# Attention over the 32 nearest keys: the weights' mask, sums and reciprocals on GpSimd for seven of eight tiles, the residual behind the first selection round

### What is the reference?

```python
diff = k_windows - q_h[:, :, None, :]
dist = jnp.sqrt((diff * diff * m_h).sum(axis=-1) + 1e-08)
dist = jnp.where(mask[None], dist, jnp.inf)
neg_d, loc = jax.lax.top_k(-dist, K)          # K = 32 of WINDOW = 64
infl = jnp.exp(-topd)
infl = infl / (infl.sum(axis=-1, keepdims=True) + 1e-08)
neighbor_v = v_h[batch_ix, top_idx]
context = jnp.einsum('btk,btkd->btd', infl, neighbor_v)
...
context = context + gate * 0.1 * heb_ctx
outs.append(q_h * context)
...
return out_sparse.reshape(Bb, Tt, NH * HD) @ decoder    # added to x
```

### What does the change do?

For tiles 0 to 6, GpSimd compares the selected values with the threshold, multiplies by exp(-dist), adds the 80 columns of each group in seven folding additions, adds 1e-8 and takes the power -1. Tile 7 keeps its weights on VectorE, with counters of its own. In `select`, the residual of tile j-2 stands behind the first of the four rounds in place of ahead of them.

```diff
 def windows_pool(pool, more):
+    def chosen(j):
+        pool.wait_ge(A["rep"], (4 * j + 4) * GROUPS)
+        pool.tensor_scalar(taken[:, :, :], work[:, j % 2], 0.5 * TAKEN, None, ALU.is_le).then_inc(A["tkn"], 1)
+        pool.wait_ge(A["tkn"], j + 1)
+        pool.wait_ge(A["infl"], j + 1)
+        pool.tensor_tensor(wsel[:, j % 2], taken[:, :, :], infl[:, j % 2], ALU.mult).then_inc(A["wsel"], 1)
+
+    def summed(j):
+        pool.wait_ge(A["wsel"], j + 1)
+        pool.tensor_tensor(fold[:, :, 0:40], wsel[:, j % 2, :, 0:40], wsel[:, j % 2, :, 40:80],
+                           ALU.add).then_inc(A["wsum"], 1)
+        # FOLDS = [(0, 20, 20), (0, 10, 10), (0, 5, 5), (0, 3, 2), (0, 2, 1), (0, 1, 1)]
+        for i, (to, other_, size) in enumerate(FOLDS):
+            pool.wait_ge(A["wsum"], SUM_STEPS * j + i + 1)
+            pool.tensor_tensor(fold[:, :, to:to + size], fold[:, :, to:to + size],
+                               fold[:, :, other_:other_ + size], ALU.add).then_inc(A["wsum"], 1)
+        pool.wait_ge(A["wsum"], SUM_STEPS * j + len(FOLDS) + 1)
+        pool.tensor_scalar(wsum[:, j % 2, :, None], fold[:, :, 0:1], 1e-8, None, ALU.add).then_inc(A["wsum"], 1)
+        pool.wait_ge(A["wsum"], SUM_STEPS * (j + 1))
+        pool.tensor_tensor(wrec[:, j % 2], wsum[:, j % 2], minus_one.to_broadcast([P, GROUPS]),
+                           ALU.pow).then_inc(A["wrec"], 1)
+
     def normalise(j):
-        pool.wait_ge(A["wsum"], 3 * j + 3)
+        if j < NT - 1:
+            pool.wait_ge(A["wrec"], j + 1)
+        else:
+            pool.wait_ge(A["lrec"], 1)
...
     for j in range(NT):
         if more and j == NT - 2:
             squares_pool(pool)
+        if j < NT - 1:
+            chosen(j)
+            summed(j)
         normalise(j)
...
 def select(j):
         dve.wait_ge(A["near"], 2 * (j + 1))
+        if j >= 2:
+            dve.wait_ge(A["tkn"], j - 1)
         for k in range(4):
+            if k == 1 and j >= 2:
+                residual(j - 2)
             src = near if k == 0 else work
...
-    def weights(j):
-        dve.wait_ge(A["rep"], (4 * j + 4) * GROUPS)
-        dve.wait_ge(A["infl"], j + 1)
-        if j >= 2:
-            dve.wait_ge(A["wn"], j - 1)
+    def last_weights():
+        j = NT - 1
+        dve.wait_ge(A["rep"], 4 * NT * GROUPS)
+        dve.wait_ge(A["infl"], NT)
+        dve.wait_ge(A["wn"], NT - 2)
...
     for j in range(NT):
         if 1 <= j < NT - 1:
             nearness(j + 1)
-        if j >= 2:
-            residual(j - 2)
         select(j)
...
         if j >= 1:
             gather(j - 1)
-        weights(j)
+        if j == NT - 1:
+            last_weights()
```

More of the change, by code:

```diff
@@ L217, in norm_tensor @@
                     ins.then_inc(ln_t, 1)
-        eps_tiles = sb("eps", [P, 5])
-        ln_eps, rms_eps, dist_eps, one, minus_half = (eps_tiles[:, i:i + 1] for i in range(5))
+        eps_tiles = sb("eps", [P, 6])
+        ln_eps, rms_eps, dist_eps, one, minus_half, minus_one = (eps_tiles[:, i:i + 1] for i in range(6))
         actx = ExitStack()
@@ L285, in program @@
         wn = asb("wn", [P, 2, GROUPS, WIDE])
+        taken = asb("taken", [P, GROUPS, KEYS])
+        fold = asb("fold", [P, GROUPS, KEYS // 2])
+        FOLDS = [(0, 20, 20), (0, 10, 10), (0, 5, 5), (0, 3, 2), (0, 2, 1), (0, 1, 1)]
+        SUM_STEPS = 1 + len(FOLDS) + 1
         wsum = asb("wsum", [P, 2, GROUPS])
@@ L292, in program @@
             hebb hebbc qp q qq vp v vt vtok vd vw sum sig h1p h1 modp mod spl m mqq nrm kT kn qn hebp nsq norm gated gateT
-            hebd qblk nblk d2p near dist max rep infl wsel wsum wn wTp wT ctx g out res
+            hebd qblk nblk d2p near dist max rep infl tkn wsel wsum wrec lsel lsum lrec wn wTp wT ctx g out res
         """.split()}
@@ L662, in weights @@
                                          infl[:, j % 2].rearrange("p a b -> p (a b)"), ALU.is_le,
[L663 to L669, removed]
+                                         ALU.mult).then_inc(A["lsel"], 1)
+                dve.wait_ge(A["lsel"], 1)
+                dve.tensor_reduce(wsum[:, j % 2], wsel[:, j % 2], AX, ALU.add).then_inc(A["lsum"], 1)
+                dve.wait_ge(A["lsum"], 1)
+                dve.tensor_scalar(wsum[:, j % 2], wsum[:, j % 2], 1e-8, None, ALU.add).then_inc(A["lsum"], 1)
+                dve.wait_ge(A["lsum"], 2)
+                dve.reciprocal(wrec[:, j % 2], wsum[:, j % 2]).then_inc(A["lrec"], 1)
             def gather(j):
@@ L1841, in _ @@
             pool.wait_ge(filled, len(pads))
-            for i, e in enumerate((LN_EPS, RMS_EPS, 1e-8, 1.0, -0.5)):
+            for i, e in enumerate((LN_EPS, RMS_EPS, 1e-8, 1.0, -0.5, -1.0)):
                 pool.memset(eps_tiles[:, i:i + 1], e)
```

### What did one profiled run look like?

How to read it: one execution, slowest core, us unless ns; L and a number is a source line. 1 busy time by engine, 2 the same in 40 slices (tenths; PEclk the granted TensorE clock), 3 DMA queues, 4 the chain that set the end, 5 groups by cost and what they waited for, 6 DMA issues and landing times.

```text
span 3960.6 us, 67966 instructions
## 1 busy us (share of the span) xinstructions
PE 3276.8 (83%) x24402; PEld 1895.5 (48%) x24402; DVE 2859.1 (72%) x8303; ACT 1944.0 (49%) x3667; POOL 850.0 (21%) x685
## 2 busy tenths in 40 slices
PE   4676766388898898987999999999579798898986
PEld 3665656122225243255776767777322225234255
DVE  4978888688885867624786867777689884876822
ACT  2322332068784765842333333333158674774842
POOL 2222222110110201001554545445210110200001
PEclk7777777699999999998999999999689999999998
DMA  3010110200010000000000000000200000010000
GB/s 62 1 33 0 33 33 1 62 17 20 1 32 6 15 23 1 2 1 33 1 1 1 1 1 1 1 1 1 62 17 15 7 30 8 5 32 1 2 1 22
DMA packets 65618, 58.12 MB, mean 15 GB/s; under 512 B 15040, under 2 KB 49152, under 8 KB 65280
## 3 DMA queue, kind: packets, MB, share of 16 engines
q1 hardware_dynamic: 65280, 53.78, 5.1%
HBM read 41.03 MB, written 12.19 MB: 13 GB/s over the span
## 4 chain that ended last, share of the span: by engine, by line
PE 57%; DVE 25%; ACT 6%; issue 5%; SPq 2%; DMA 2%; PEld 1%; POOL 1%; PEldq 0%; DVEq 0%; another core or an unknown queue 0%; ACTq 0%; POOLq 0%
DVE mpart L1182 10%; PE ps L1249 8%; PE ps L1610 6%; PE ps L1366 6%; PE ps L1377 5%; PE ps L1638 5%; PE ps L1237 5%; PE ps L1167 5%; DVE work L652 4%; DVE best L649 3%; PE ps L1624 3%; PE ps L1521 3%; ACT probs L1351 2%; PE ps L561 2%; PE ps L1525 1%
## 5 line engine op out<-in xcount | busy, mean ns | idle before, releaser
L1182 DVE TENSOR_REDUCE mpart<-ps 128x1 f32<-128x512 f32 x2048 | 1256.5, 679 | 193.1 <-PE ps L1167 180.0
L1351 ACT ACTIVATE probs<-ps 128x512 f32<-128x512 f32 x2048 | 1112.6, 597 | 442.5 <-PE ps L1237 397.7
L1249 PE MATMUL ps<-probs,v_aug 128*32 128x256 f32 x8192 | 667.8, 399 | 21.0 <-ACT attT L1343 11.6
L1167 PE MATMUL ps<-k_op,q_op 62*128 62x512 bf16 x2048 | 424.3, 411 | 169.6 <-DVE mpart L1182 131.9
L1237 PE MATMUL ps<-q_op,k_op 64*128 64x512 bf16 x2048 | 410.8, 398 | 86.7 <-SPq L150 40.8
L1666 ACT ACTIVATE c_p<-ps,c_shift 128x128 f32<-128x128 f32 (+7 forms) x256 | 190.3, 743 | 528.9 <-DVE c_shift L1710 528.9
L1415 DVE SCALAR_TENSOR_TENSOR src<-ps,wt,src 128x128 f32<-128x128 f32 x512 | 144.1, 344 | 418.7 <-PE ps L1377 418.7
L1237 PEld LDWEIGHTS ps<-q_op,k_op 64*128 64x128 bf16 x2048 | 99.0, 93 | 531.7 <-ACT probs L1351 401.8
L1756 POOL TENSOR_TENSOR c_p<-c_p,c_rec 128x128 f32<-128x128 f32 (+7 forms) x256 | 293.2, 1147 | 265.7 <-DVE c_rec L1717 265.0
L1249 PEld LDWEIGHTS ps<-probs,v_aug 128*32 128x32 f32 x8192 | 164.6, 109 | 313.8 <-issue 226.7
L1638 PEld LDWEIGHTS ps<-c_pT,c_v 128*128 128x128 f32 x2304 | 286.4, 192 | 56.9 <-issue 49.0
(11 more groups left out here) (233 smaller groups left out, 4692.5 us busy)
## 6 DMA issues: line engine op xcount, KB each, us to landing
q_op<-q_dram SPq DMA_DIRECT2D x384, 32.0 KB
v_win<-v_dram SPq DMA_DIRECT2D x32, 320.0 KB, 7.2
q_dram<-q_part SPq DMA_DIRECT2D x24, 256.0 KB, 2.1
k_op<-k_dram SPq DMA_DIRECT2D x64, 48.0 KB
v_dram<-v_tok SPq DMA_DIRECT2D x4, 512.0 KB, 3.6
f_w<-in_L_ffn_w SPq DMA_DIRECT2D x2, 1024.0 KB
k_op<-k_dram SPq DMA_DIRECT2D x64, 32.0 KB
q_op<-sh SPq DMA_DIRECT2D x128, 4.0 KB, 1.8
```

What stands on the lines that cost most here:

```text
L1167: pe.matmul(PS[:, MAX_AT + (i + r) % MAX_BANKS, :], q_op[rows, 2 * u + p, qt * P:(qt + 1) * P], k_op[rows, u, half * HALF:(half + 1) * HAL ...
L1182: dve.tensor_reduce(mpart[:, col:col + 1], PS[:, MAX_AT + (i + r) % MAX_BANKS, :], AX, ALU.max).then_inc(F["mxd"], 1)
L1249: ins = pe.matmul(PS[32 * h:32 * h + 32, 6, cols], v_aug[:, kt, u, :], probs[:, g % 2, h, cols], start=(kt == 0 and part == 0), stop=(kt = ...
L1351: act.activation(probs[:, g % 2, h, :], PS[:, i % SCORE_BANKS, :], ACT.Exp, scale=scale).then_inc(F["p"], 1)
```

### What were the times without the change?

| | before |
|---|---|
| median of 3 runs | 3955.47 us (3943.3 to 3963.16) |
| the profiled execution: its own time | 3962.56 us |
| its span in the profile, granted clock | 3960.6 us, 0.908 |
| busy in the whole span | PE 83%, DVE 72%, ACT 49%, POOL 21% |
| the four window batches, 62 to 712 us: busy | PE 436.94, DVE 555.30, ACT 200.55, POOL 156.23 us |
| granted clock there, and from 712 us on | 0.76 and 0.94 |
| GpSimd TENSOR_SCALAR of 128x8 (8 of them) | 242 ns mean |
| VectorE waiting in the window batches | 56.4 us for distances (8 times), 30.0 us in the residual (19 times), 10.9 us in the gather (4 times) |

### Faster or slower?

About level: a run takes 0.35% more time than it did.

The changed kernel takes 3969.01 us (median, 3960.35 to 3977.21) against 3954.97 us in the same runs: a ratio of 1.0035, 95% interval 1.002 to 1.005. It is slower by a third of a per cent, where 39 us less were forecast. The profiled execution has a span of 3970.3 us.

What follows compares the result with a forecast made beforehand. VectorE was taken to set a middle tile's 17.14 us; with later weights, two tiles take 31.5 us. Gains of 10 to 11 us a batch, 42 in four, less 3 for hold-ups, give 39 us: 3917 us, range 3892 to 3946.

Steps and rivals of the forecast that it cites:

- What bounds the stage: Middle tile of the window batches: VectorE sets its 17.14 us, idle only for the residual's 1.59 us wait for TensorE's decode.
- The removal of the mask and sums: VectorE, gather to nearness: mask, sums and reciprocals go, about 1.95 us of 3.16 us leave, the gather keeps 1.2.
- The residual's move: VectorE's selection: residual behind a 2.8 us round, its wait mostly filled, 1.0 us saved and 0.6 us left.
- The length of the GpSimd chain: GpSimd, end of selection to the weights: about a dozen dependent instructions taking 9 us, against 4.6 before.
- TensorE's chain behind the weights: Transposition, copy, context and distances of the tile after the next, once the weights are there: 9.3 us.
- The sum: Loop over two middle tiles: 9 us, 9.3, nearness 0.9, selection with residual and wait 12.2; 31.5 us, 15.75 each.
- tiles 0 and 1: First two tiles of each window batch: they wait for the value loads and distances and gain nothing.
- The strongest way to the other side: GpSimd chain takes 14 us, not 9, through small strided instructions; tile 18.1 us, about 3975 us; slower overall given 0.07.
- the 3 us set aside for hold-ups: Window batches: some small VectorE operations may be held up by busy GpSimd; 3 us taken off the 42 us gain.

### Why was the prediction wrong?

**The main cause.** The change makes the kernel 14 us slower because the weights of a tile reach TensorE about 10 us after its selection in place of 4.6, TensorE idles for them (6.73 us in the tile read), and the granted clock is at 0.50 (1.2 GHz) when it starts again: transposes, context and distances take 14.8 us in place of 9.2. In the four window batches TensorE waited for weights 17 times; the 15 waits of 4.6 to 8.5 us were each followed by transposes at the half clock (1.94 us), the two of 1.4 and 2.2 us by transposes of 1.08 and 1.20 us. Before the change there were four such waits, none over 2.1 us. VectorE, freed of its work, waits for them, 3.62 us in the gather and 6.75 us in the nearness, in every second tile of the stretch read. Over the four window batches 55.6 us of work left VectorE, but its waits for distances, context and decode grew from 103.5 to 162.1 us, by 58.6. With the weights' move alone the kernel took 3987.93 us against 3952.10 before; with the residual's move alone, 3928.0.

**What bounds the stage: right for the kernel before.** The prediction said that VectorE's instructions and one wait of 1.59 us for the decode set the 17.14 us of a tile. With the residual behind the first selection round and nothing else, the tile took 15.47 us without a wait. The removal of the mask and sums was put at 1.95 us; with the sums and the power issued behind the scaling, so that the weights came early, three of four tiles of the last batch took 13.44 us, 2.03 less than those 15.47.

**The residual's move: right in kind, too small.** It was put at 1.0 us of the 1.6 us wait, with 0.6 left over. It gave 1.67 us a tile and 24 us in all; the fear that decode would still be running a round later was hardly borne out: of 32.4 us in 20 waits of the residual, 4.6 us in 2 were left.

**The length of the GpSimd chain: 9 us forecast, 10.05 measured.** Threshold and product were taken as near 1.29 us each and took 1.82 and 1.54; the folds took 2.6 us against an estimated 2.4; power and scaling were near their terms (power 1.67 against 1.66). The Trainium skill, "GPSIMD Engine Reference", section 3.1, says of elementwise work that GpSimd takes about twice VectorE's time on an fp32 addition. Here the ratio is wider for the mask, since VectorE does it in one fused instruction of 0.82 us and GpSimd in two, 3.36 us together.

**The step that failed: TensorE's chain behind the weights.** It was put at 9.3 us, read from a tile of the kernel before in which context and distances ran at a granted clock of 1.00. That figure belongs to the idle times of that kernel. There TensorE idled in front of the decode, so the half clock fell on the decode (0.50 from 116.4 us), and four microseconds of decode and two of transposes came before the context. The change moves the long idle time behind the decode, straight in front of the chain that counts. The Trainium skill, "TensorE: Matmul & The Clock Gate", section "HAM oscillation — how this bites in real kernels", describes a kernel in which each wait between two bursts of products puts the array back to its half clock, so that each burst starts cold; this trace agrees for the long wait, with 1.00 ahead of the 6.73 us of idle time and 0.50 behind it, while the 2.59 us of idle time in front of the decode left the clock at 1.00. That the idle time is what brings the clock down is read from these stretches and from the run with products put into the idle time, described below; what exactly sets the moment of the fall stays open.

**The sum, done again.** Forecast for two tiles: 9 + 9.3 + 13.1 = 31.5 us, rounded up. Measured: 10.1 from the end of selection to the weights, 14.9 from there to the nearness, 12.3 for nearness and selection, 37.4 us. Of the 5.9 us missed, 5.6 are the slow clock and about 1 the longer GpSimd chain, less 0.8 in the last term, where no wait for the decode was left. With 16 products of constants, whose results nobody reads, put in front of the transposes, a pair of tiles whose clock stayed up took 31.05 us; over four tiles of the last batch it was 64.7 us against 74.8. That this pair meets the 31.5 forecast is in part luck: its terms were 10.3, 8.4 and 12.3 us, one longer and two shorter than forecast. In total that kernel gained only about 10 us on the changed one (ratios 1.0010, interval 0.9995 to 1.0026, and 1.0035, interval 1.002 to 1.005): it was 7.9 us behind near the end of the third batch and won 16.6 us from there on. The clock fell in some tiles all the same (a context of 3.78 us in the second batch), and the extra products may also have held up the next batch's projections. So the clock's full price over all four batches is not measured; that it turns the last batch from faster than before (64.7 against 67.2) to slower (74.8) is.

**A second thing the forecast missed.** In these middle tiles, even with TensorE at full clock, moving the weights gains nothing over the residual's move alone: 31.05 us for two tiles against 30.9. The gain that the prediction ascribed to the whole was the residual's. The latency of the weights gives back the two microseconds that leave VectorE. Near the ends of the batches it was different: tiles 0 and 1 were put at no gain, but of the 25.5 us that the middle tiles lost in the four batches, 16 came back outside them; which work gave them back was not tested.

**The strongest way to the other side** was told as a GpSimd chain of 14 us, with 18.1 us a tile (its terms give 36.5 us for two, 18.25 each) and about 3975 us in all. The time came near that, and two tiles took 37.4 us, but by luck: the chain grew only to 10 us, and most of what the forecast missed came by the clock.

**Load on GpSimd is not the cause.** With all of its instructions kept and only the sums and the power issued behind the scaling, the kernel took 3914.22 us against 3952.10 before. That kernel leaves out the division by the sum, and it gains by weights that come about 5 us earlier. VectorE's selection took the same time an instruction before and after the change (226 and 225 ns), so nothing of the 3 us set aside for hold-ups shows there.

### What carries over to other kernels?

Work that is taken from the busiest engine to a slower one must be priced by how much later its result arrives, along the loop that comes back to the busiest engine, and not by the time freed. If that loop passes through TensorE, look where the change puts TensorE's idle time: a duration read at the full clock is good only while the same work stands ahead of it, and an idle stretch of 6.7 us in front of the critical products nearly doubled transposes and context here (1.94 and 3.78 us against 1.04 and 2.05). And try the parts of a change singly: here one gained 24 us and the other lost 36.

### What did the runs show of the hardware?

- A GpSimd comparison of one 128x640 f32 tile with a constant takes 1.82 us, longer than the product of two such tiles (1.54 us) or of one tile with a broadcast operand (1.29 us). An addition of 128x8 takes 0.21 us, one of 128x320 takes 0.86 us; the power of 128x8 takes 1.67 us and that of 128x4 1.01 us.
- The half clock can come back soon after work at the full one: behind 16 products of constants put in front of the transposes (3.74 us at full speed), an idle time of 1.56 us, transposes of 1.08 us and another 1.10 us of idle time, the context still took 3.78 us; at another place, with 2.18 us in place of the 1.56, it took 2.05. With early weights and no such products, 1.46 us of idle time in front of the transposes was followed by a context of 3.79 us in one tile and of 2.05 us in another. So the length of that one idle time does not by itself tell the clock behind it. Filling an idle stretch in part is not a sure way to hold the clock.
- MAX8 and MATCH_REPLACE8 on VectorE took 226 and 225 ns on average both with GpSimd busy for 156 us of this stage and with it busy for more than twice that.
